# A binary residual block on eight cores: one residual add in eight moves from GpSimd to VectorE, in place in PSUM

## The chip, the cores and the metric

The kernel runs on the eight cores of one Trainium2 chip, all with the same program. Each core computes the whole first convolution of the block for itself, and its own 32 of the 256 channels of the second. The metric is the device time of the slowest core in microseconds (us), taken as the median of several runs.

## The reference, cut to what matters

32 images of 256 channels and 28 x 28 pixels. Two layers of a binary network, each a convolution of signs, a batch norm over all images, a residual add and a two-sided leaky function:

```python
def layer(x, alpha, beta, w, g, b, pos, neg):
    a = alpha * (sign((x - beta) / alpha) + beta)      # in effect
    out = batchnorm(conv3x3(a, binarize_weight(w)), g, b)
    out = out + x
    return pos * relu(out) - neg * relu(-out)
x1  = layer(x, alpha_a1, beta_a1, w1, g1, b1, pos1, neg1)
out = layer(x1, alpha_a2, beta_a2, w2, g2, b2, pos2, neg2)
```

The part that matters here is `out + x` of the first layer, for the upper 128 channels of some images.

## The kernel before, in words

The 256 channels are two halves of 128 partitions, `o = 0` (lower) and `o = 1` (upper). A core's channels are rolled so that its own 32 are the first partitions of the lower half.

The first phase (up to about 250 us) computes the first convolution for all images as integers in `conv`, and the sums for the batch norm. The second phase (about 270 to 430 us) goes once more over the images. For image `m` and half `o`:

- TensorE writes what the batch norm and the positions add to the result into the PSUM bank pair `prod[:, o]` (`spread`, L462 to L468, called by `finish_spread`, L518). For most upper halves it first adds the input x itself there, with two fp32 multiplications by the identity (`finish_input`, L506 to L516; each is recorded as two instructions, so L515 stands x4).
- VectorE scales `conv` and adds the PSUM bank: `normalize`, L938 to L947, into `late`. Each adds one to `fin_used`, and TensorE may write the bank again.
- GpSimd adds x to the lower half in `late` (`add_input`, L1155, the instruction L1159). In one image of four, `(m - 6) % 4 == 3`, so images 1, 5, ... 29, it adds x to the upper half too (L1163), and TensorE leaves it out (`upper_by_pool`, L230). GpSimd also makes box sums of the signs in three parts (`box_sums`, L1131 to L1153), the last of them (L1151) right after the adds of such an image.
- ScalarE takes two signs per half (`signs2`, L689 to L710): upper half first, but lower half first in the images where GpSimd adds the upper half. It begins image m only when `larger_sign(m - 2)` is done.
- VectorE takes the larger of the signs, three images later (`larger_sign`, L949, the instruction L951). These are the inputs of the second convolution, which TensorE works off between the spreads in pieces (`products2` L531, `channel_sums` L426, `spread2` L550).

The order of work is written out by hand: each engine has one loop over m, and `step = (m - 6) % 4` says what else it does in an iteration. VectorE's loop (L1069 to L1088) does, per image, `larger_sign(m - 3)`, `normalize(m, 0)`, something by step, `normalize(m, 1)`, something by step: at step 0 `own_branch` (L957) between the two and `own_maxout` (L961) behind them, at step 1 a copy of channel sums (L972), at step 2 `copy_z2` (L966), at step 3 `statistics2` (L982, the instructions L989) at the end, from image 13 on. The images 1, 5, ... 29 are those of step 3.

SP's queue (L351 to L366) loads each half of x three images ahead, as soon as the half buffer is free, and moves a core's own 32 channels to `x1(g)`. Its waits stand in one queue, so their order matters:

```python
for o in (0, 1) if upper_by_pool(m) else (1, 0):
    if o == 0:
        sp.wait_ge(x_added, m + 1)
    elif upper_by_pool(m):
        sp.wait_ge(upper_added, m // QUAD + 1)
    else:
        sp.wait_ge(fin_term, 2 * m + 2)
```

Of the kernel before, what the change touches and what calls it, by code (L numbers as in the profile page):

```python
# [16 lines left out]
IMAGES, CHANNELS, SIDE = 32, 256, 28  # L17
# [6 lines left out]
TILE = ROWS * SIDE  # L24
QUAD = 128 // OWN
QUADS = IMAGES // QUAD
# [16 lines left out]
Q_SLOTS, X_SLOTS, V_SLOTS = 10, 3, 4  # L43
# [30 lines left out]
def binary_resnet_block(nc, x, w1, w2, params, ident16, rows16, const32, out):  # L74
# [5 lines left out]
    with ctx:  # L80
# [8 lines left out]
        xs = sb("xs", [128, X_SLOTS, HALVES, PIX], fp32)  # L89
# [3 lines left out]
        late = sb("late", [128, V_SLOTS, HALVES, PIX], fp32)  # L93
# [73 lines left out]
        prod = ctx.enter_context(nc.psum_tensor("prod", [128, GROUPS, 2, 512], fp32))  # L167
# [59 lines left out]

            return prod[:, 1, 0, :] if g else term[:, 0, :]

        def upper_by_pool(m):  # L230

            return (m - START) % QUAD == QUAD - 1

# [15 lines left out]
        half_loaded = [[sem(f"half_loaded{o}{s}") for s in range(X_SLOTS)] for o in range(HALVES)]  # L249
# [32 lines left out]
        fin_term = sem("fin_term")  # L282
        fin_used = sem("fin_used")
        x_added = sem("x_added")
        upper_added = sem("upper_added")
# [36 lines left out]
        @block.sync  # L322
        def _(sp):
            part = FAN // W1_PARTS

            def load_x(n):
                sp.dma_start(xs[:, n % X_SLOTS, :, :].rearrange("p o f -> p (o f)"), x[n]).then_inc(
                    x_loaded[n % X_SLOTS], 16)

            def load_half(m, o):  # L330

                sp.dma_start(xs[:, m % X_SLOTS, o, :], x[m, :, o * PIX:(o + 1) * PIX]).then_inc(
                    half_loaded[o][m % X_SLOTS], 16)

            for o in range(HALVES):
                for c in range(W1_PARTS):
                    sp.dma_start(wraw[:, o, c * part:(c + 1) * part],
                                 w1[o * 128:(o + 1) * 128, c * part:(c + 1) * part]).then_inc(w1_loaded[o][c], 16)
            for k in range(X_SLOTS):
                load_x(k)  # L340
            sp.dma_start(w2raw, w2).then_inc(w2_loaded, 16)
            sp.dma_start(masks[:, :, :].rearrange("p a b -> p (a b)"), rows16[:, 128:].bitcast(fp16)).then_inc(masks_loaded, 16)
            for k in range(X_SLOTS, IMAGES):

                sp.wait_ge(q_ready, k - X_SLOTS + 1)
                load_x(k)
            sp.wait_ge(q_ready, IMAGES)
            for m in range(X_SLOTS):
                for o in (1, 0):
                    load_half(m, o)  # L350
            for m in range(IMAGES):  # L351
                g, j = m // QUAD, m % QUAD

                for o in (0, 1) if upper_by_pool(m) else (1, 0):
                    if o == 0:
                        sp.wait_ge(x_added, m + 1)
                    elif upper_by_pool(m):
                        sp.wait_ge(upper_added, m // QUAD + 1)
                    else:
                        sp.wait_ge(fin_term, 2 * m + 2)  # L360
                    if m + X_SLOTS < IMAGES:
                        load_half(m + X_SLOTS, o)


                sp.wait_ge(fin_used, 2 * (QUAD * g + 1) + 2)
                sp.dma_start(x1(g)[OWN * j:OWN * j + OWN, :], late[0:OWN, m % V_SLOTS, 0, :]).then_inc(own_moved[j], 16)  # L366
            for g in range(QUADS):
                sp.wait_ge(out_ready, g + 1)
                sp.dma_start(out[g], x1(g)).then_inc(out_stored, 16)
            sp.wait_ge(out_stored, 16 * QUADS)  # L370

        @block.tensor
        def _(pe):
# [144 lines left out]
            def finish_spread(m, o):  # L518
                if m == 0 and o == 0:
                    pe.wait_ge(place_ready, 3)  # L520
                if m == 1 and o == 0:
                    pe.wait_ge(place_ready, 4)
                if m:

                    pe.wait_ge(fin_used, 2 * m + o - 1)
                add = o == 1 and not upper_by_pool(m)
                if add and m:
                    finish_input(m)
                spread(prod[:, o, :, :], m, o, start=not add).then_inc(fin_term, 1)
# [103 lines left out]
        def _(act):  # L633
# [55 lines left out]
            def signs2(m):  # L689

                slot = m % V_SLOTS
                if m == 0:
                    act.wait_ge(maxout_ready, 1)
                    act.wait_ge(group_done, GROUPS * IMAGES)
                if m >= Q_SLOTS:
                    act.wait_ge(q2_used, (m - Q_SLOTS) // QUAD + 1)
                if m >= 2:
                    act.wait_ge(q2_ready, m - 1)
                for o in (0, 1) if upper_by_pool(m) else (1, 0):
                    if o == 0:  # L700
                        act.wait_ge(x_added, m + 1)
                    elif upper_by_pool(m):
                        act.wait_ge(upper_added, m // QUAD + 1)
                    else:
                        act.wait_ge(fin_used, 2 * m + 2)
                    nc.scalar.activation(inner(m)[:, o, :, :], late[:, slot, o, :].rearrange(rc, c=SIDE), ACT.Sign,  # L706
                                         bias=bias_sign[:, o:o + 1], scale=scale_pos[:, o:o + 1])
                    last = nc.scalar.activation(other_sign[:, m % 2, o * PIX:(o + 1) * PIX], late[:, slot, o, :],  # L708
                                                ACT.Sign, bias=bias_sign[:, o:o + 1], scale=scale_neg[:, o:o + 1])
                last.then_inc(signs_done, 1)  # L710
# [90 lines left out]
        def _(dve):  # L801
# [136 lines left out]
            def normalize(m, o):  # L938
                slot = m % V_SLOTS
                dve.wait_ge(fin_term, 2 * m + o + 1)  # L940
                if m >= V_SLOTS and o == 0:
                    old = m - V_SLOTS
                    dve.wait_ge(signs_done, old + 1)
                    dve.wait_ge(own_moved[old % QUAD], 16 * (old // QUAD + 1))
                stt(late[:, slot, o, :].rearrange("p (r c) -> p r c", r=2),  # L945
                    conv[:, m, o, :].rearrange("p (r c) -> p r c", r=2), scale[:, o:o + 1], prod[:, o, :, 0:TILE],
                    ALU.mult, ALU.add).then_inc(fin_used, 1)  # L947

            def larger_sign(m):  # L949
                dve.wait_ge(signs_done, m + 1)  # L950
                tt(inner(m), inner(m), other_sign[:, m % 2, :].rearrange("p (o r c) -> p o r c", o=HALVES, c=SIDE),  # L951
                   ALU.max).then_inc(q2_ready, 1)
# [10 lines left out]
            def copy_z2(g):  # L963
                dve.wait_ge(z2_done, g + 1)
                for r in range(2):
                    last = copy(z2(g)[:, TILE * r:TILE * r + TILE], z2_bank(g, r)[:, 0:TILE])  # L966
                last.then_inc(z2_copied, 1)
# [101 lines left out]
            for m in range(IMAGES + 3 * QUAD):  # L1069
                g, step = (m - START) // QUAD, (m - START) % QUAD  # L1070
                if 0 <= m - 3 < IMAGES:
                    larger_sign(m - 3)
                if m < IMAGES:
                    normalize(m, 0)
                if step == 0 and 0 <= g < QUADS:
                    own_branch(g)
                if step == 1 and 0 <= g < QUADS:
                    copy_channel_sums2(g)
                    if g == QUADS - 1:
                        last_box_sums()  # L1080
                if step == 2 and 0 <= g - 1 < QUADS - 1:
                    copy_z2(g - 1)
                if m < IMAGES:
                    normalize(m, 1)
                if step == 0 and 0 <= g < QUADS:
                    own_maxout(g)
                if step == 3 and 0 <= g - 1 < QUADS:
                    statistics2(g - 1)  # L1088
            norm_coefficients2()
            ts(diagonal, ident32, scale2, None, ALU.mult).then_inc(diagonal_ready, 1)  # L1090
# [14 lines left out]
        def _(pool):  # L1105
# [49 lines left out]
            def add_input(m):  # L1155
                slot = m % V_SLOTS
                pool.wait_ge(half_loaded[0][m % X_SLOTS], 16 * (m // X_SLOTS + 1))
                pool.wait_ge(fin_used, 2 * m + 1)
                tt(late[:, slot, 0, :], late[:, slot, 0, :], xs[:, m % X_SLOTS, 0, :], ALU.add).then_inc(x_added, 1)  # L1159
                if upper_by_pool(m):  # L1160
                    pool.wait_ge(half_loaded[1][m % X_SLOTS], 16 * (m // X_SLOTS + 1))
                    pool.wait_ge(fin_used, 2 * m + 2)
                    tt(late[:, slot, 1, :], late[:, slot, 1, :], xs[:, m % X_SLOTS, 1, :], ALU.add).then_inc(upper_added, 1)  # L1163

            for s in range(Q_SLOTS):
                nc.gpsimd.memset(q[:, s, :].bitcast(fp32), 0.0).then_inc(zeroed, 1)
# [92 lines left out]
```

## Time and profile before

| | |
|---|---|
| median of 3 runs | 452.75 us (452.35 to 453.96) |
| the profiled execution | 453.17 us |
| its span, first to last instruction, slowest core | 451.4 us (cores 447.5 to 451.4) |
| VectorE busy | 405.3 us, 90% |
| TensorE busy | 380.7 us, 84% |
| ScalarE busy | 341.3 us, 76% |
| GpSimd busy | 164.7 us, 36% |

A row of the timeline gives the start, the duration, the engine, the line of the kernel, the operation and its tiles, and in brackets the idle time ahead of it with the instruction that ended it. An instruction that has been dispatched and waits for something inside its engine counts as busy. L12 is line 12 of the kernel. VectorE is DVE in the rows, ScalarE ACT, GpSimd POOL, TensorE PE.

### The profile page before, as it was taken

How to read it: one execution, taken by the hardware profiler on the slowest of the kernel's cores; microseconds unless marked ns; L12 is line 12 of the kernel's file. 1: busy time of each engine (PE TensorE's matmuls, PEld its weight loads, DVE VectorE, ACT ScalarE, POOL GpSimd, SP SyncE). 2: the span in 40 equal slices, each digit the busy share in tenths (PEclk: the TensorE clock that was granted, in tenths of full speed). 3: DMA queues.
4: the chain of work that ended last, by engine and by line, in shares of the span. 5: the costliest groups of instructions: out<-in, count | busy, mean ns of one | idle time of the engine just before them, and what ended most of it. 6: DMA issues, size and time to landing. Idle time of an engine off the chain costs nothing.

```text
span 451.4 us, 8393 instructions; the slowest of 8 cores (447.5 to 451.4 us)
## 1 busy us (share of the span) xinstructions
PE 380.7 (84%) x3281; PEld 189.4 (42%) x3281; DVE 405.3 (90%) x622; ACT 341.3 (76%) x430; POOL 164.7 (36%) x145
## 2 busy tenths in 40 slices
PE   0299799999999999999999547799879989797962
PEld 0154354555555555555545212244434434343531
DVE  4679999989899898998989976899999999999586
ACT  1988778878788788887856538887979779796055
POOL 7003015240030401204021008558768577595022
PEclk9999899999999999999999855699998999997987
DMA  7976332332423423321060007786665766740006
GB/s 203 339 226 219 110 106 86 130 111 104 144 96 120 144 81 134 134 84 70 13 203 0 0 1 203 222 233 186 204 197 166 239 176 192 209 124 19 3 36 249
DMA packets 18279, 62.22 MB, mean 138 GB/s; under 512 B 2624, under 2 KB 3008, under 8 KB 18112
## 3 DMA queue, kind: packets, MB, share of 16 engines
q1 hardware_dynamic: 17664, 61.45, 43.2%
q8 instruction: 26, 0.43, 0.4%
q10 hardware_dynamic: 576, 0.24, 0.2%
q14 instruction: 13, 0.11, 0.1%
HBM read 55.26 MB, written 3.21 MB: 130 GB/s over the span
## 4 chain that ended last, share of the span: by engine, by line
PE 51%; DVE 24%; POOL 10%; issue 8%; ACT 3%; DMA 3%; SPq 1%; DVEq 0%; POOLq 0%; ACTq 0%
PE prod L500 37%; DVE late L945 6%; DVE q L951 3%; PE term L466 3%; PE prod L515 3%; DMA xs<-x 3%; DVE conv L961 3%; POOL late L1159 2%; PE prod L543 2%; POOL late L1163 2%; POOL hor L1147 2%; DVE late L900 1%; DVE late L915 1%; PE prod L452 1%; POOL box L1151 1%
## 5 line engine op out<-in xcount | busy, mean ns | idle before, releaser
L500 PE MATMUL prod<-q,w1t 128*128 128x392 f16 (+3 forms) x1152 | 204.4, 331 | 0.7 <-ACT w1t L728 0.6
L500 PEld LDWEIGHTS prod<-q,w1t 128*128 128x128 f16 x1152 | 107.4, 98 | 84.9 <-issue 14.1
L706 ACT ACTIVATE q<-late,small 128x784 f16<-128x784 f32 x64 | 66.2, 1035 | 24.0 <-DVE q L951 22.3
L1159 POOL TENSOR_TENSOR late<-late,xs 128x784 f32<-128x784 f32 x32 | 59.8, 1868 | 57.5 <-DVE late L945 56.5
L674 ACT ACTIVATE late<-prod 128x784 int16<-128x784 f32 x64 | 52.6, 823 | 27.8 <-PE prod L500 27.8
L1140 POOL TENSOR_TENSOR vert<-sums 128x420 f16<-128x420 f16 x8 | 7.3, 908 | 177.4 <-ACT sums L686 177.4
L945 DVE SCALAR_TENSOR_TENSOR late<-conv,small,prod 128x784 f32<-128x784 int16 x64 | 64.4, 1020 | 8.0 <-PE prod L466 7.9
L908 DVE TENSOR_TENSOR conv<-conv,late 128x1568 int16<-128x1568 int16 x64 | 66.7, 1042 | 0.1
L915 DVE SCALAR_TENSOR_TENSOR late<-conv,term 128x784 f32<-128x784 int16 x60 | 58.0, 966 | 9.5 <-PE term L466 7.9
L708 ACT ACTIVATE w1t<-late,small 128x784 f16<-128x784 f32 x64 | 65.7, 1027 | 0.0
L900 DVE SCALAR_TENSOR_TENSOR late<-late,prod 128x784 int16<-128x784 int16 x64 | 61.8, 966 | 3.6 <-ACT late L674 3.5
L679 ACT ACTIVATE late<-late 128x784 f32<-128x784 f32 x64 | 54.4, 850 | 3.7 <-DVE late L915 3.7
L642 ACT ACTIVATE q<-xs,small 128x1568 f16<-128x1568 f32 x32 | 54.0, 1687 | 0.7 <-DMA xs<-x 0.7
L515 PE MATMUL prod<-xs,c 128*128 128x392 f32 x96 | 45.0, 599 | 4.5 <-DVE late L945 4.5
L543 PE MATMUL prod<-q,w2t 128*32 128x378 f16 (+3 forms) x792 | 40.9, 347 | 3.2 <-DVE conv L966 3.2
L951 DVE TENSOR_TENSOR q<-q,w1t 128x1568 f16<-128x1568 f16 x32 | 41.4, 1294 | 0.7 <-ACT w1t L708 0.7
L674 ACT ACTIVATE conv<-prod 128x784 int16<-128x784 f32 x32 | 26.4, 824 | 15.8 <-PE prod L500 15.8
L466 PE MATMUL prod<-box,place 64*128 64x392 f16 x136 | 24.2, 368 | 12.0 <-DVE late L945 10.4
L900 DVE SCALAR_TENSOR_TENSOR conv<-conv,prod 128x784 int16<-128x784 int16 x32 | 30.9, 967 | 0.1
L515 PEld LDWEIGHTS prod<-xs,c 128*128 128x128 f32 x96 | 18.9, 218 | 21.3 <-DVE late L945 9.3
L543 PEld LDWEIGHTS prod<-q,w2t 128*32 128x32 f16 x792 | 20.0, 101 | 18.2 <-issue 6.4
L466 PE MATMUL term<-box,place 64*128 64x392 f16 x120 | 20.6, 339 | 3.8 <-DVE late L915 3.8
(164 smaller groups left out, 379.0 us busy)
## 6 DMA issues: line engine op xcount, KB each, us to landing
xs<-x SPq DMA_DIRECT2D x32, 784.0 KB, 4.5
xs<-x SPq DMA_DIRECT2D x64, 392.0 KB, 4.4
conv<-late SPq DMA_DIRECT2D x32, 98.0 KB, 3.8
out<-conv SPq DMA_DIRECT2D x8, 392.0 KB, 2.5
conv<-w SPq DMA_DIRECT2D x6, 384.0 KB, 8.5
conv<-w SPq DMA_DIRECT2D x1, 1152.0 KB, 17.7
c<-const ACTq DMA_DIRECT2D x1, 128.0 KB, 10.1
masks<-rows SPq DMA_DIRECT2D x1, 98.0 KB, 17.3
```

Of the source, the lines that this page charges most:

```text
L466: last = nc.tensor.matmul(bank[:, r, 0:TILE], place[part, n % QUAD, o, :], box[part, n // QUAD, :], start=start, stop=True)
L500: last = nc.tensor.matmul(prod[:, i, r, 0:TILE].rearrange(rc, c=SIDE)[:, part[0], part[1]], w1c[:, GROUP_CHUNKS * i + c, :], window(n, h, ...
L515: nc.tensor.matmul(prod[:, 1, r, 0:TILE], ident32, xs[:, m % X_SLOTS, 1, TILE * r:TILE * r + TILE], start=True, stop=False)
L543: last = nc.tensor.matmul(z2_bank(g, r)[OWN * j:OWN * j + OWN, 0:TILE].rearrange(rc, c=SIDE)[:, part[0], part[1]], w2t[:, h, tap, :], wind ...
L674: nc.scalar.activation(to.rearrange("p (r c) -> p r c", r=2), prod[:, i, :, 0:TILE], ACT.Copy, scale=1.0 / PACK).then_inc(upper_ready, 1)
L706: nc.scalar.activation(inner(m)[:, o, :, :], late[:, slot, o, :].rearrange(rc, c=SIDE), ACT.Sign, bias=bias_sign[:, o:o + 1], scale=scale_ ...
L708: last = nc.scalar.activation(other_sign[:, m % 2, o * PIX:(o + 1) * PIX], late[:, slot, o, :], ACT.Sign, bias=bias_sign[:, o:o + 1], scal ...
L900: stt(to.rearrange("p (r c) -> p r c", r=2), up.rearrange("p (r c) -> p r c", r=2), -PACK, prod[:, i, :, 0:TILE], ALU.mult, ALU.add).then_ ...
L908: tt(whole, whole, hl[:, n % 2, i - 1, :, :].rearrange("p o f -> p (o f)"), ALU.add).then_inc(ready, 1)
L915: stt(z[:, o, :].rearrange("p (r c) -> p r c", r=2), conv[:, n, o, :].rearrange("p (r c) -> p r c", r=2), 1.0, bank[:, :, 0:TILE], ALU.mul ...
L945: stt(late[:, slot, o, :].rearrange("p (r c) -> p r c", r=2), conv[:, m, o, :].rearrange("p (r c) -> p r c", r=2), scale[:, o:o + 1], prod ...
L1159: tt(late[:, slot, 0, :], late[:, slot, 0, :], xs[:, m % X_SLOTS, 0, :], ALU.add).then_inc(x_added, 1)
```

## The change

In images 1, 5, ... 29, GpSimd no longer adds x to the upper half. VectorE adds it to the spread in PSUM, in place (`add_upper`), before its `normalize(m, 1)` reads the bank; a semaphore stands between the two. `upper_added` now counts this VectorE instruction. In these images SP and ScalarE take the upper half first, as in all others; ScalarE waits for `normalize`, SP still for `upper_added`. Where there is a `statistics2` at step 3 and an image is left, it moves between the add and `normalize(m, 1)`.

```diff
-        def upper_by_pool(m):
+        def upper_by_vector(m):
             return (m - START) % QUAD == QUAD - 1
...
-                for o in (0, 1) if upper_by_pool(m) else (1, 0):
+                for o in (1, 0):
                     if o == 0:
                         sp.wait_ge(x_added, m + 1)
-                    elif upper_by_pool(m):
+                    elif upper_by_vector(m):
                         sp.wait_ge(upper_added, m // QUAD + 1)
...
-                add = o == 1 and not upper_by_pool(m)
+                add = o == 1 and not upper_by_vector(m)
...
-                for o in (0, 1) if upper_by_pool(m) else (1, 0):
+                for o in (1, 0):
                     if o == 0:
                         act.wait_ge(x_added, m + 1)
-                    elif upper_by_pool(m):
-                        act.wait_ge(upper_added, m // QUAD + 1)
                     else:
                         act.wait_ge(fin_used, 2 * m + 2)
...
+            def add_upper(m):
+
+                dve.wait_ge(fin_term, 2 * m + 2)
+                dve.wait_ge(half_loaded[1][m % X_SLOTS], 16 * (m // X_SLOTS + 1))
+                tt(prod[:, 1, :, 0:TILE], xs[:, m % X_SLOTS, 1, :].rearrange("p (r c) -> p r c", r=2), prod[:, 1, :, 0:TILE],
+                   ALU.add).then_inc(upper_added, 1)
...
                 if step == 2 and 0 <= g - 1 < QUADS - 1:
                     copy_z2(g - 1)
+                if m < IMAGES and upper_by_vector(m):
+                    add_upper(m)
+                if step == 3 and 0 <= g - 1 < QUADS and m < IMAGES:
+                    statistics2(g - 1)
                 if m < IMAGES:
+                    if upper_by_vector(m):
+                        dve.wait_ge(upper_added, m // QUAD + 1)
                     normalize(m, 1)
                 if step == 0 and 0 <= g < QUADS:
                     own_maxout(g)
-                if step == 3 and 0 <= g - 1 < QUADS:
+                if step == 3 and 0 <= g - 1 < QUADS and m >= IMAGES:
                     statistics2(g - 1)
...
                 tt(late[:, slot, 0, :], late[:, slot, 0, :], xs[:, m % X_SLOTS, 0, :], ALU.add).then_inc(x_added, 1)
-                if upper_by_pool(m):
-                    pool.wait_ge(half_loaded[1][m % X_SLOTS], 16 * (m // X_SLOTS + 1))
-                    pool.wait_ge(fin_used, 2 * m + 2)
-                    tt(late[:, slot, 1, :], late[:, slot, 1, :], xs[:, m % X_SLOTS, 1, :], ALU.add).then_inc(upper_added, 1)
```

## Rows read from the trace of the kernel before

**Rows 1.** The page: TensorE's granted clock, in tenths, in 40 slices of 11.3 us.

```profile
PEclk9999899999999999999999855699998999997987
```

**Rows 2.** Busy us of each engine (instructions) in 20 us, clock, DMA share, GB/s.

```profile
380.00:400.00 20.00, 17.46 (x260) 8.06 (x252) 20.00 (x22) 16.79 (x19) 15.02 (x10) 1.00 0.67 199
```

**Rows 3.** Timeline of VectorE, 379 to 391 us (start us, us, engine, line, operation).

```profile
379.20 1.96 DVE L945 SCALAR_TENSOR_TENSOR late<-conv,small,prod 128x784 f32<-128x784 int16 x2
381.09 1.03 DVE L989 BATCH_NORM_STATS2 zst<-conv 128x6 f32<-128x392 f32 x2
382.03 1.55 DVE L951 TENSOR_TENSOR q<-q,w1t 128x1568 f16<-128x1568 f16 x1
383.51 1.02 DVE L945 SCALAR_TENSOR_TENSOR late<-conv,small,prod 128x784 f32<-128x784 int16 x1
384.45 1.29 DVE L957 TENSOR_SCALAR conv<-conv,small 128x784 f32<-128x784 f32 x1
385.66 1.02 DVE L945 SCALAR_TENSOR_TENSOR late<-conv,small,prod 128x784 f32<-128x784 int16 x1
386.60 2.68 DVE L961 SCALAR_TENSOR_TENSOR conv<-conv,prm 128x784 f32<-128x784 f32 x1
389.21 0.96 DVE L951 TENSOR_TENSOR q<-q,w1t 128x1568 f16<-128x1568 f16 x1
390.09 1.02 DVE L945 SCALAR_TENSOR_TENSOR late<-conv,small,prod 128x784 f32<-128x784 int16 x1
```

**Rows 4.** VectorE's lines L945, L957, L961: count, duration min/median/max in ns.

```profile
L945 DVE SCALAR_TENSOR_TENSOR late<-conv,small,prod x64: 1012/1019/1031, 269.9 to 410.0; 128x784 f32<-128x784 int16 x64
L957 DVE TENSOR_SCALAR conv<-conv,small x8: 624/1288/1294, 293.0 to 417.3; 128x784 f32<-128x784 f32 x8
L961 DVE SCALAR_TENSOR_TENSOR conv<-conv,prm x8: 1033/2680/2694, 295.3 to 417.9; 128x784 f32<-128x784 f32 x8
```

**Rows 5.** Timeline of GpSimd, 379 to 392 us.

```profile
379.95 0.86 POOL L1148 TENSOR_TENSOR sums<-vert,masks 128x392 f16<-128x392 f16 x1
380.88 1.87 POOL L1159 TENSOR_TENSOR late<-late,xs 128x784 f32<-128x784 f32 x1
382.70 2.60 POOL L1163 TENSOR_TENSOR late<-late,xs 128x784 f32<-128x784 f32 x1
385.27 1.26 POOL L1151 TENSOR_TENSOR box<-hor,sums 128x392 f16<-128x392 f16 x1
386.61 1.85 POOL L1159 TENSOR_TENSOR late<-late,xs 128x784 f32<-128x784 f32 x1
391.26 1.86 POOL L1159 TENSOR_TENSOR late<-late,xs 128x784 f32<-128x784 f32 x1 [2.80 <-DVE late L945]
```

**Rows 6.** Timeline of VectorE, 422 us: the second waits for the first by semaphore.

```profile
422.55 0.36 DVE L979 TENSOR_TENSOR sums<-vert,masks 128x392 f16<-128x392 f16 x1
422.95 0.36 DVE L980 TENSOR_TENSOR box<-hor,sums 128x392 f16<-128x392 f16 x1
```

**Rows 7.** Timeline of VectorE, 290 to 308 us, around images 5 and 9.

```profile
290.13 1.98 DVE L951 TENSOR_TENSOR q<-q,w1t 128x1568 f16<-128x1568 f16 x1
...
295.27 1.55 DVE L961 SCALAR_TENSOR_TENSOR conv<-conv,prm 128x784 f32<-128x784 f32 x1
...
307.11 2.50 DVE L951 TENSOR_TENSOR q<-q,w1t 128x1568 f16<-128x1568 f16 x1
```

**Rows 8.** Timeline of TensorE: images 2, 6, 26, 28, and the end.

```profile
273.85 2.95 PE L515 MATMUL prod<-xs,c 128*128 128x392 f32 x4 [0.48 <-DVE late L945]
...
293.94 0.34 PE L466 MATMUL prod<-box,place 64*128 64x392 f16 x2
...
381.90 1.58 PE L515 MATMUL prod<-xs,c 128*128 128x392 f32 x4
...
391.17 0.34 PE L466 MATMUL prod<-box,place 64*128 64x392 f16 x2 [1.40 <-DVE late L945]
...
413.44 5.93 PE L543 MATMUL prod<-q,w2t 128*32 128x392 f16 x72 [3.18 <-DVE conv L966]
```

## The prediction

> **What bounds the kernel now.** I first read the page's clock line: in the second phase, from 270 us on, the granted TensorE clock is low only until about 290 us [rows 1]. Then the busy times of 380 to 400 us: VectorE 20.00 of 20 us, TensorE 17.46, ScalarE 16.79, GpSimd 15.02 [rows 2]. So VectorE sets the pace, four images every 18.5 us. An added VectorE instruction looks like pure loss, and it must be asked what VectorE is doing in those 20.00 us.
>
> The timeline answers that [rows 3]. `normalize` (L945) always takes 1.02 us, whatever GpSimd does: 1012 to 1031 ns over 64 of them [rows 4]. But L957 takes 0.62 us at best and 1.29 in the middle, L961 1.03 at best and 2.68 in the middle [rows 4], and `larger_sign` (L951) is 0.96 in one row and 1.55 in another [rows 3]. The long ones all stand beside a GpSimd instruction. GpSimd's L1159 of 386.61 ends at 388.46, and L961, which began at 386.60, ends at 389.28: 0.82 us later, about its own undisturbed length [rows 3, 5]. L951 of 382.03 ends at 383.58, 0.83 after the L1159 that ended at 382.75. It works the other way too: L1163 ends at 385.30, 1.72 after that L951, where an undisturbed add takes 1.84. So L951, L957 and L961 on one side and GpSimd's instructions on the other run one at a time; who is first finishes, the other waits. L945, which reads one operand from PSUM, takes no part. Per four images VectorE thus waits, in image 26 alone, 0.59 us in L951, 0.67 in L957 and 1.65 in L961: 2.9 us that the rows call busy.
>
> **The change, part by part.** Call images 1, 5, ... 29 marked (eight). In each, GpSimd loses one add (L1163) and VectorE gains one, in place in PSUM.
>
> *Price of the new add.* No row shows VectorE writing PSUM. Nearest is L945: same 784 columns, one operand from SBUF, one from PSUM: 1.02 us, 0.94 from start to start, since the next starts 0.08 before the end [rows 3, 4]. Lower bound 0.54 (L957 undisturbed, less 0.08), upper bound 2.6 (L961 behind GpSimd). I take 0.94. Where `normalize` must wait for it at once (images 1, 5, 9), the start-to-start is 1.06: L980, which waits for L979 by semaphore, starts 0.04 after L979's end [rows 6]. From image 13 on, the moved `statistics2` (0.94) stands between the two, so that wait costs nothing; without it, it would cost 0.12.
>
> *A normal group, images 25 and 26* [rows 3, 5]. Before: second `normalize` of 25 at 380.14, the next group's L951 at 389.21: 9.07 us. After: add 380.14, statistics 381.08, `normalize` 382.02, L951 382.96. GpSimd's L1159 ends at 382.75 and its box add L1151 now follows at 382.70; undisturbed it should last 0.86 like L1148 [rows 5], to 383.56. L951 waits for that and ends 0.83 later, 384.39; the next starts at 384.31, 0.80 later than now (383.51). There it turns: GpSimd's L1159 of image 26, no longer queued behind L1163 and L1151, can start only 0.15 after `normalize` ends (391.26 against 391.11), thus at 385.48. L957 starts at 385.25, is first, takes 0.62 and frees VectorE at 385.79. L1159 ends 1.72 after it, at 387.59. `normalize` 385.79, L961 386.73 to 388.41 (0.82 after 387.59), next L951 at 388.34. Gain **0.87 us**, for images 13, 17, 21, 25, 29: 4.35.
>
> *Image 9.* There are no statistics, and L951 (307.11, 2.50 us) waits till 308.78 for GpSimd anyway [rows 7]. Add and semaphore bring it to 308.17, still early, so the add is hidden; without this cover it would cost 1.06. The second half then gains 0.80 + 0.87 = **1.67**.
>
> *Image 5.* L951 (290.13) waits for a GpSimd add till 291.28; with the added 1.06 it starts at 291.19, so this is hidden too. L957 gains nothing, as `normalize` of image 6 waits for the spread that TensorE starts at 293.94 [rows 8]. L1159 ends about 295.31, so L961 of 295.27 runs at its 1.03 instead of 1.55: **0.52**.
>
> *Image 1.* Here TensorE waits for `normalize` before its four fp32 matmuls, 2.95 us at the granted 0.5 clock (1.2 GHz) [rows 1, 8]. Nothing hides the add: a loss of **1.06**.
>
> *The rest, each at nothing.* TensorE issues the same instructions. Its L515 for image 26 will wait for the later `normalize` (383.04, now 381.90), take 1.58, and its spread 0.34 [rows 8]: ready near 385.1, VectorE asks at 385.79; without that 0.7 it would be late next. The spread that the add itself waits for is issued long before. ScalarE's order flips for marked images; it starts them behind L951 and has 3.2 us spare per 20 [rows 2]. On SP's queue the wait for the marked upper half becomes the first of its image: `upper_added` comes at about 381.2, not 385.3, then the wait for `x_added`, so neither load nor the following move of x1 is later, and no transfer is added. On GpSimd's queue, the box adds come 1.7 us earlier, ending TensorE's wait for them. At the end TensorE waits 3.18 us for VectorE's copy [rows 8], so what VectorE gains is passed on.
>
> **Sum:** +1.06 - 0.52 - 1.67 - 4.35 = -5.5 us. The profiled execution took 453.17 us (span 451.4, 1.8 around it), so 447.7; the median of the runs is 0.4 lower, so **447.2**.
>
> A rule bears on the unmeasured add: "SBUF — State Buffer" of the Trainium skill (section "SBUF: two separate sides") says that VectorE contends with GpSimd for a port pair when an instruction has two SBUF inputs or runs in a 2-port mode. By this, the add, with one input in PSUM, stays outside, and the sum stays -5.5; the 64 rows of L945 agree. "VectorE: DVE Perf Modes" (section "The DRAIN you can't avoid") says a semaphore between instructions costs nothing extra; by that image 1 would cost 0.94 and the sum be -5.6, but the trace's L979 and L980 speak for a small cost.
>
> **Rivals.**
> *Slower: L957 loses its race.* If GpSimd's L1159 of image 26 takes the turn ahead of L957 (it decides when it starts before 385.33, where I give it 385.48), L957 waits for its whole length: L1159 385.48 to 387.32, L957 ends 0.44 later as it now does behind L1163 (385.30, 385.74), `normalize` 387.68, L961 388.62, next L951 389.56: 0.35 worse than now. Five groups +1.75, image 9 0.80 - 0.35 = 0.45 gained, image 5 0.55 lost, image 1 1.06: +2.9 us, **455.7**. For it: the margin is 0.15 us, and L961 lost at 386.60 against 386.61. Against: L961 could only begin when `normalize` ended at 386.68, so it came second. The page "SBUF — State Buffer" (same section) calls this an exclusive lock held for the whole instruction by the one that starts first; by it the outcome hangs on that order alone, as in the rows.
> *The add is caught.* If its SBUF operand makes it take turns, it waits in group 25 for L1148 (ends 380.81), ends at 381.70 and delays L1159 to 383.42; `normalize` of 26 starts at 384.98. Gains shrink to 0.20 for five, 1.0 and 0.5: -1.4 us, **451.4**. Against: L945.
> *TensorE at half clock.* If the longer wait before L515 lowers the clock in some groups, spreads come late there. One whole group's L515 at 2.95 instead of 1.58 costs up to 1.4 us; three such groups give **451**, against it that TensorE now waits 1.40 us in one piece elsewhere in each group at clock 1.00 [rows 2, 8].
> *L951 is first.* If the three instructions ahead are 0.21 us shorter in all, L951 takes the turn before L1151 and nothing of the add remains in five groups: 4.0 more, **443.2**.
> *The change does nothing:* it can't be; eight adds visibly move. A zero net would be a sum of the above.
>
> **Chances.** Forecast 0.61 (445.5 to 450), L951 first 0.06, add caught 0.11, half clock 0.10 (half of it beyond 450.5), race lost 0.12. No change means within 0.5% (450.5 to 455.0), about what a measurement of this kernel can tell. Faster: 0.61 + 0.06 + 0.05 + 0.02 = 0.74; same: 0.09 + 0.05 = 0.14; slower 0.12. The range takes in both middle rivals, leaves out the race and most of "L951 first": **444.5 to 452.2**.
>
> **What would show it.** Eight new VectorE instructions of about 1.02 us reading xs and PSUM; L961 with a median near 1.7 instead of 2.68; L957 at 0.62; L1163 gone, L1151 of 0.86; a period of 17.6 instead of 18.5 us; image 6 reached without delay beyond image 1's 1.06. Wrong would be: L957 near 2.3 (race lost), an add of 1.6 beside GpSimd (caught), L945 waiting for L466 in every group (TensorE).

## The result and the profile after

The changed kernel takes **446.38 us** (446.06 to 446.93) against 453.02 for the kernel before: ratio 0.986, 95% interval 0.984 to 0.988. The forecast was 447.2, in a range of 444.5 to 452.2. A repeat on another chip (the run copy_later below, whose edit had no effect) gave 445.32, ratio 0.983 (0.981 to 0.986). All medians here are of executions in the kernels' fast state; one execution of run 7 (465.23 us) and one of run 8 (451.99 us) fell in a slower one and are left out.

VectorE is as full as before (the busy times of 20 us, columns as in [rows 2]; this and all rows of the changed kernel are of its slowest core, number 2):

```profile
380.00:400.00 20.00, 17.73 (x232) 8.21 (x236) 20.00 (x23) 16.22 (x18) 11.88 (x9) 1.00 0.64 189
```

It has 23 instructions in the 20.00 us where it had 22, and GpSimd stands at 11.88 instead of 15.02. The timeline of VectorE over images 25 and 26 answers to [rows 3] (L943 is `normalize`, L951 the new add, L994 the statistics, L956 `larger_sign`, L962 `own_branch`, L966 `own_maxout`):

```profile
376.51 1.02 DVE L943 SCALAR_TENSOR_TENSOR late<-conv,small,prod 128x784 f32<-128x784 int16 x1
377.45 0.97 DVE L951 TENSOR_TENSOR prod<-xs,prod 128x784 f32<-128x784 f32 x1
378.33 1.02 DVE L994 BATCH_NORM_STATS2 zst<-conv 128x6 f32<-128x392 f32 x2
379.28 1.01 DVE L943 SCALAR_TENSOR_TENSOR late<-conv,small,prod 128x784 f32<-128x784 int16 x1
380.21 1.57 DVE L956 TENSOR_TENSOR q<-q,w1t 128x1568 f16<-128x1568 f16 x1
381.70 1.02 DVE L943 SCALAR_TENSOR_TENSOR late<-conv,small,prod 128x784 f32<-128x784 int16 x1
382.64 0.62 DVE L962 TENSOR_SCALAR conv<-conv,small 128x784 f32<-128x784 f32 x1
383.18 1.02 DVE L943 SCALAR_TENSOR_TENSOR late<-conv,small,prod 128x784 f32<-128x784 int16 x1
384.12 1.70 DVE L966 SCALAR_TENSOR_TENSOR conv<-conv,prm 128x784 f32<-128x784 f32 x1
385.74 0.96 DVE L956 TENSOR_TENSOR q<-q,w1t 128x1568 f16<-128x1568 f16 x1
```

And GpSimd's, which answers to [rows 5] (L1170 is the lower add, L1159 and L1162 are parts of the box sums, the last of them called the box add below):

```profile
377.25 0.86 POOL L1159 TENSOR_TENSOR sums<-vert,masks 128x392 f16<-128x392 f16 x1
378.20 1.87 POOL L1170 TENSOR_TENSOR late<-late,xs 128x784 f32<-128x784 f32 x1
380.01 0.94 POOL L1162 TENSOR_TENSOR box<-hor,sums 128x392 f16<-128x392 f16 x1
382.89 2.09 POOL L1170 TENSOR_TENSOR late<-late,xs 128x784 f32<-128x784 f32 x1 [1.95 <-DVE late L943]
```

Read them side by side. The new add (377.45) is issued in the middle of GpSimd's L1159 and neither of the two is longer than alone. `larger_sign` (380.21) waits for the box add, which ends at 380.95, and ends 0.83 later. `own_branch` (382.64) starts 0.25 ahead of GpSimd's lower add and takes its bare 0.62. The lower add ends at 384.98, 1.72 behind `own_branch`; `own_maxout` ends 0.84 after it, at 385.82, having waited 0.67 instead of 1.65 us. From the second row (where `normalize` stood before) to the next group's `larger_sign` it is 8.29 us; it was 9.07. The durations over all groups (count, min/median/max in ns) answer to [rows 4]:

```profile
L951 DVE TENSOR_TENSOR prod<-xs,prod x8: 964/968/972, 273.6 to 395.2; 128x784 f32<-128x784 f32 x8
L962 DVE TENSOR_SCALAR conv<-conv,small x8: 612/616/623, 294.8 to 413.1; 128x784 f32<-128x784 f32 x8
L966 DVE SCALAR_TENSOR_TENSOR conv<-conv,prm x8: 1027/1692/1697, 297.1 to 413.7; 128x784 f32<-128x784 f32 x8
```

On TensorE, the wait ahead of the fp32 matmuls of image 26 is there, and harmless; the wait at the end is shorter and, unlike in [rows 8], the 72 matmuls behind it run at full speed (3.12 us at a granted clock of 1.00; 5.93 us before):

```profile
380.39 1.55 PE L515 MATMUL prod<-xs,c 128*128 128x392 f32 x4 [1.09 <-DVE late L943]
...
409.22 3.12 PE L543 MATMUL prod<-q,w2t 128*32 128x392 f16 x72 [2.21 <-DVE conv L971]
```

The granted clock of the slowest core there, before and after (it is the third number from the right, behind TensorE's busy time and its instructions):

```profile
414.00:416.00 2.00, 2.00 (x28) 0.50 0.00 0
```

```profile
410.00:412.00 2.00, 2.00 (x56) 1.00 0.00 0
```

Where the time went, from the timelines of VectorE on all eight cores (medians over the cores, counted from the start of the first `normalize` to the end of each `own_maxout`; the last row goes to the start of the last statistics instruction):

| us | before | after | difference | forecast |
|---|---|---|---|---|
| to the first `own_maxout` (images 0 to 6) | 26.10 | 25.81 | -0.29 | +0.54 |
| to the second (image 9's group) | 18.48 | 16.83 | -1.65 | -1.67 |
| to the seventh (five groups) | 92.44 | 88.54 | -3.90 | -4.35 |
| from the eighth to the last statistics | 8.30 | 6.65 | -1.65 | 0 |

The four differences sum to -7.5, near what the cores' own median spans did (449.4 to 441.5 us). The slowest core, which the time goes by, gained less: its span went from 451.4 to 444.3, 7.1 less, and the profiled execution is the fastest of the four of the changed kernel, so 6.6 stay between the medians.

### The profile page after: what moved, and what is told of

The parts are those of the page before. It is cut to its first block and busy times, and to the rows that moved or that the text cites. A ratio compares the mean times of both kernels' runs of the same rounds, so it can differ in the third digit from the quotient of the medians.

```text
span 444.3 us, 8401 instructions; the slowest of 8 cores (440.4 to 444.3 us)
## 1 busy us (share of the span) xinstructions
PE 377.3 (85%) x3281; PEld 188.4 (42%) x3281; DVE 400.1 (90%) x630; ACT 341.9 (77%) x430; POOL 145.3 (33%) x137
## 5 line engine op out<-in xcount | busy, mean ns | idle before, releaser
L1170 POOL TENSOR_TENSOR late<-late,xs 128x784 f32<-128x784 f32 x32 | 61.3, 1914 | 71.9 <-DVE late L943 71.4
L943 DVE SCALAR_TENSOR_TENSOR late<-conv,small,prod 128x784 f32<-128x784 int16 x64 | 64.9, 1020 | 8.2 <-PE prod L466 8.1
L515 PE MATMUL prod<-xs,c 128*128 128x392 f32 x96 | 43.7, 584 | 11.0 <-DVE late L943 10.9
L956 DVE TENSOR_TENSOR q<-q,w1t 128x1568 f16<-128x1568 f16 x32 | 40.1, 1253 | 0.7 <-ACT w1t L706 0.7
L543 PE MATMUL prod<-q,w2t 128*32 128x378 f16 (+3 forms) x792 | 37.7, 327 | 2.2 <-DVE conv L971 2.2
L674 ACT ACTIVATE conv<-prod 128x784 int16<-128x784 f32 x32 | 26.4, 824 | 16.1 <-PE prod L500 16.1
L515 PEld LDWEIGHTS prod<-xs,c 128*128 128x128 f32 x96 | 18.6, 215 | 28.4 <-DVE late L943 19.9
L543 PEld LDWEIGHTS prod<-q,w2t 128*32 128x32 f16 x792 | 19.1, 96 | 15.1 <-issue 3.9
```

The lines of the kernel that those rows point to most:

```text
L515: nc.tensor.matmul(prod[:, 1, r, 0:TILE], ident32, xs[:, m % X_SLOTS, 1, TILE * r:TILE * r + TILE], start=True, stop=False)
L543: last = nc.tensor.matmul(z2_bank(g, r)[OWN * j:OWN * j + OWN, 0:TILE].rearrange(rc, c=SIDE)[:, part[0], part[1]], w2t[:, h, tap, :], wind ...
L674: nc.scalar.activation(to.rearrange("p (r c) -> p r c", r=2), prod[:, i, :, 0:TILE], ACT.Copy, scale=1.0 / PACK).then_inc(upper_ready, 1)
```

## The experiments

Ratios are to the kernel before on the same chip. "Period" is the time between two `own_maxout` in a middle group: 18.5 us before, 17.7 after. The code shown is cut to what matters.

**1. The new add left out** (no_vector_add).

```diff
-                tt(prod[:, 1, :, 0:TILE], xs[:, m % X_SLOTS, 1, :].rearrange("p (r c) -> p r c", r=2), prod[:, 1, :, 0:TILE],
-                   ALU.add).then_inc(upper_added, 1)
...
-                        dve.wait_ge(upper_added, m // QUAD + 1)
```

SP then waits in these images for `fin_term`, as in all others.

> The changed kernel without the add that VectorE makes in place in PSUM (eight images lack x in the upper half; everything else stays). Theory of turns (VectorE's L951, L957, L961 of before and GpSimd's instructions run one at a time, and most of the new add lies in time that VectorE would wait anyway): image 1 gains 1.0 us, image 9 nothing, because larger_sign of image 10's iteration waits for GpSimd's add either way; in the five groups from image 13 on larger_sign arrives before GpSimd's box add and goes first, so 0.9 us each (period 16.8 instead of 17.7 us). Together 5.4 us less than the changed kernel's 446.4: 441.0, ratio to the kernel before 0.974. Rival (each VectorE instruction costs its own time, 0.9 to 1.0 us in all eight images): 7.4 us less, 439.0, and image 9's group gets shorter by 1.0 like the others.

Measured: 442.81 us, ratio 0.977 (0.975 to 0.978). The period is 16.8 us, and image 9's group takes 16.8 us with the add and without: there the add is free, as the theory of turns says and its rival doesn't. The total is 1.8 us above the expected 441.0. Half of that is the stretch from the eighth `own_maxout` to the last statistics, 7.5 us here, 0.8 more than in the changed kernel (run 9 deals with it); the other half is image 1, where 1.0 was expected and the medians of the first stretch, 25.8 us in both, show nothing (see run 7).

**2. GpSimd's add left out** (no_pool_add), of the kernel before.

```diff
-                    tt(late[:, slot, 1, :], late[:, slot, 1, :], xs[:, m % X_SLOTS, 1, :], ALU.add).then_inc(upper_added, 1)
```

The waits of SP and ScalarE for `upper_added` become those of the other images.

> The kernel before without GpSimd's eight upper adds (eight images lack x in the upper half), and nothing in their place; ScalarE's and SP's order and the place of the statistics stay as before. GpSimd is busy only 36% of the span, so by its load alone nothing should move: 453.0 (rival: idle engine, 0 to 1 us, through TensorE's wait for the box adds of 0.75 us per group). Theory of turns: each removed add frees about 0.7 us in L957, 1.0 in L961 and 0.6 to 0.9 in L951: a period of 16.8 instead of 18.5 us, in all 11 to 12.5 us less, 441 to 442, ratio 0.974, the same within 0.5 us as the changed kernel without its VectorE add. If the other order of ScalarE and SP or the moved statistics have a share of their own, these two differ by more than 1 us.

Measured: 442.52 us, 0.976 (0.975 to 0.978), period 16.8. Eight instructions of an engine that is 36% busy, of 1.84 us each where nothing disturbs them, cost the kernel 10.7 us. By the medians over the cores 8.4 of them lie in the five middle groups and 1.7 in image 9's. Runs 1 and 2 agree within 0.3 us, so the new order on ScalarE and SP and the place of the statistics have no share that can be seen.

**3. GpSimd's add kept beside VectorE's** (pool_add_kept), in images 5, 9, ... 29, its result unused.

```diff
+                if upper_by_vector(m) and m > 1:
+                    pool.wait_ge(x_added, m + 1)
+                    pool.wait_ge(fin_used, 2 * m + 2)
+                    tt(spare(0, 1), late[:, slot, 0, :], late[:, slot, 0, :], ALU.add).then_inc(doubled, 1)
```

> The changed kernel, with a GpSimd add of the same size (two fp32 operands from SBUF, 784 columns) into a dead buffer in images 5, 9, ... 29, after normalize of the upper half, where the old add stood. Nothing waits for it. Theory of turns: L957's successor waits for it again (1.3 instead of 0.62 us) and L961's successor for the lower add queued behind it (2.6 to 2.7 instead of 1.7): +1.0 us in each of six or seven groups, 452 to 454, ratio 0.998 to 1.003, so the whole gain is given back by an instruction that nobody waits for. Rival (the gain came from the data path: the upper half ready earlier for ScalarE, TensorE and SP): 446.4 to 447, since all of these waits stay as in the changed kernel.

Measured: 452.93 us, 0.9993 (0.998 to 1.001), period 18.4. The whole gain is given back, by an instruction that nobody waits for. About 4.8 us of it are given back in image 9's and the middle groups, and 1.7 us at the end, where TensorE waits 2.88 us and its clock falls again (see "The end" below). `own_branch` (L963 here) and `own_maxout` (L967), as durations over the groups:

```profile
L963 DVE TENSOR_SCALAR conv<-conv,small x8: 620/911/918, 295.1 to 418.2; 128x784 f32<-128x784 f32 x8
L967 DVE SCALAR_TENSOR_TENSOR conv<-conv,prm x8: 1034/2684/2697, 297.4 to 418.8; 128x784 f32<-128x784 f32 x8
```

`own_maxout` is back at 2.68 us. `own_branch` waits 0.3 and not 0.67 as expected: the kept add (L1175) starts later than the old one did, so `larger_sign` goes ahead of it, and the queue behind it (box add L1163, lower add L1171) delays the lower add just as much:

```profile
384.17 2.09 POOL L1175 TENSOR_TENSOR conv<-late 128x784 f32<-128x784 f32 x1 [0.39 <-DVE late L944]
386.23 1.26 POOL L1163 TENSOR_TENSOR box<-hor,sums 128x392 f16<-128x392 f16 x1
387.57 1.85 POOL L1171 TENSOR_TENSOR late<-late,xs 128x784 f32<-128x784 f32 x1
```

**4. `own_branch` behind `normalize(m, 1)`** (branch_late), so that GpSimd's lower add is ahead of it.

```diff
-                if step == 0 and 0 <= g < QUADS:
-                    own_branch(g)
                 if step == 1 and 0 <= g < QUADS:
...
                 if step == 0 and 0 <= g < QUADS:
+                    own_branch(g)
                     own_maxout(g)
```

> The changed kernel with own_branch moved behind normalize(m, 1), directly ahead of own_maxout. All work stays. Theory of turns, with the race of the prediction lost on purpose: GpSimd's lower add of image 26 has started (0.15 us after normalize(m, 0)) when own_branch is issued, so own_branch takes 1.5 to 1.7 us instead of 0.62 and own_maxout then 1.03 instead of 1.69: +0.4 to +0.5 us per group, 449 in all (ratio 0.991). Rival (no such turns; only order): 446.4, own_branch stays at 0.62.

Measured: 449.63 us, 0.993 (0.990 to 0.995), period 18.1, so +0.4 a group.

```profile
L962 DVE TENSOR_SCALAR conv<-conv,small x8: 621/1595/1609, 297.3 to 416.5; 128x784 f32<-128x784 f32 x8
L966 DVE SCALAR_TENSOR_TENSOR conv<-conv,prm x8: 1033/1034/1035, 298.0 to 417.2; 128x784 f32<-128x784 f32 x8
```

The same 0.62 us instruction takes 1.60 when it is issued behind GpSimd's add instead of 0.25 us ahead of it.

**5. The statistics in their old place** (statistics_after).

```diff
-                if step == 3 and 0 <= g - 1 < QUADS and m < IMAGES:
-                    statistics2(g - 1)
...
-                if step == 3 and 0 <= g - 1 < QUADS and m >= IMAGES:
+                if step == 3 and 0 <= g - 1 < QUADS:
```

> The changed kernel with statistics2 in its old place, behind normalize(m, 1), so that normalize waits at once for the add's semaphore. Theory of turns: the wait costs 0.12 us, but larger_sign behind it waits for GpSimd's box add anyway (1.57 us in the changed kernel, 1.45 expected here), so the period stays 17.7 us and the time 446.4 (0 to +0.3). Rival (the moved statistics matter): the five waits add 0.6 us, 447.0, or, if TensorE's wait of 1.1 us for the upper normalize ahead of L515 is on the path, the time falls by up to 1 us a group.

Measured: 444.85 us, 0.982 (0.980 to 0.985); the repeat of the changed kernel on the same chip took 445.32, so no difference. The period is 17.7. On VectorE's timeline the wait for the semaphore appears between L951 and L943, and `larger_sign` (L956) is shorter by it:

```profile
358.11 0.97 DVE L951 TENSOR_TENSOR prod<-xs,prod 128x784 f32<-128x784 f32 x1
359.11 1.03 DVE L943 SCALAR_TENSOR_TENSOR late<-conv,small,prod 128x784 f32<-128x784 int16 x1
...
361.00 1.43 DVE L956 TENSOR_TENSOR q<-q,w1t 128x1568 f16<-128x1568 f16 x1
```

Start to start is 1.00 us instead of 0.88, and 1.43 + 0.12 makes 1.55: the 0.12 comes out of the wait for GpSimd.

**6. The copy made later** (copy_later).

```diff
                 if step == 2 and 0 <= g - 1 < QUADS - 1:
+                    if m == IMAGES + 2:
+                        for c in range(2):
+                            nc.vector.bn_stats(wst[:, c, :], z2(0)[:, TILE * c:TILE * c + TILE])
                     copy_z2(g - 1)
```

> The changed kernel with two more bn_stats of 392 columns (0.95 us together, their result unused) on VectorE just ahead of the copy that TensorE waits for at its end (2.21 us in the changed kernel, 3.19 in the kernel before). Theory that the end's unforecast gain of 1.6 us is TensorE's clock: the wait is about 3.15 us again, the granted clock falls to 0.5 behind it, the 72 matmuls take 4.4 to 5.9 us instead of 3.12 and the time grows by 2.2 to 3.0 us, to about 449. Rival (the 1.6 us come from something else in the changed order): 0.95 us more, 447.3, and the 72 matmuls stay at 3.12.

The condition never holds (the last copy is made at m = IMAGES), so this is the changed kernel once more: 445.32 us, 0.983. It serves as the repeat that runs 5 and 7 are held against.

**7. Image 1 by GpSimd again** (first_by_pool).

```diff
-            return (m - START) % QUAD == QUAD - 1
+            return (m - START) % QUAD == QUAD - 1 and m != 1
+
+        def upper_by_pool(m):
+
+            return m == 1
```

with the old waits of SP and ScalarE and the old GpSimd add for that image.

> The changed kernel, but image 1's upper half is added by GpSimd as before (the other seven by VectorE). Theory: in image 1 nothing hides VectorE's add (1.06 us between the two normalizes), so from normalize of image 0 to own_maxout of image 6 this takes 1.0 us less on cores with the same clock: 445.4. As the clock there rises at different moments on different cores, 0 to 1.5 us less. Rival (the add is hidden there too, by the loads of x): 446.4.

Measured: 444.54 us, 0.982 (0.979 to 0.984), 0.8 less than the repeat; the intervals of the two ratios overlap. The traces say more about the first stretch, from the first `normalize` to the end of the first `own_maxout`. In the five profiles in which VectorE adds in image 1 and nothing else is changed there (the changed kernel, runs 5, 6, 8 and 9) the eight cores take 25.8 to 27.4 us, with medians of 25.8 to 26.6 and the longest at 27.4 each time. In the four in which it doesn't (runs 1, 2, 7 and 11) they take 24.6 to 26.4, with medians of 25.6 to 25.8 and the longest at 26.0 to 26.4. So the add costs the longest core about 1.0 us, near the forecast 1.06; the medians move by 0 to 1.0 us, as the clock rises at another moment on each core.

**8. A better place for the box add** (box_add_late).

```diff
+                if step == 1 and 0 <= g - 1 < QUADS - 1:
+                    pool.wait_ge(q2_ready, min(m - 2, IMAGES))
+                    box_sums(QUADS + g - 1, 2)
                 if m < IMAGES:
                     add_input(m)
-                if step and 0 <= g < QUADS - 1:
+                if step in (1, 2) and 0 <= g < QUADS - 1:
                     box_sums(QUADS + g, step - 1)
...
-                if step == 1 and 0 <= g - 1 < QUADS:
-                    spread2(g - 1, (0, 1) if g - 1 < QUADS - 1 else (1,))
+                if step == 1 and g - 1 == QUADS - 1:
+                    spread2(g - 1, (1,))
+                if step == 2 and 0 <= g - 1 < QUADS - 1:
+                    spread2(g - 1)
```

> The changed kernel with GpSimd's box add moved from the end of step 3 to step 1 of the next group, after larger_sign there and ahead of the lower add, where GpSimd stood idle; TensorE's spread2 moves from step 1 to step 2 for that. All work stays. Theory of turns: larger_sign at step 0 then takes 0.97 instead of 1.57 us, and the box add meets no VectorE instruction that takes turns, so the period is 17.1 instead of 17.7 us in five or six groups: 443 to 444, ratio 0.979. Rivals: the larger_sign of step 2 now waits longer, because the lower add is pushed back behind the box add (period 17.7 or more, 446.4 or slower); or TensorE becomes late with the spread for the upper normalize of image 26 (its slack of 0.65 us shrinks to 0.05).

Measured: 442.86 us, 0.977 (0.975 to 0.980). The period is 17.14 us. On VectorE (L958 is `larger_sign`, L979 the copy of channel sums):

```profile
359.75 0.96 DVE L958 TENSOR_TENSOR q<-q,w1t 128x1568 f16<-128x1568 f16 x1
...
366.75 0.59 DVE L979 CAST vert<-term 128x420 f16<-128x420 f32 x1 [0.18 <-POOL box L1164]
...
368.21 1.23 DVE L958 TENSOR_TENSOR q<-q,w1t 128x1568 f16<-128x1568 f16 x1
```

The `larger_sign` of step 0 is down to its bare 0.96 from 1.57. Neither rival came true, and this beats the kernel before by 2.3% and the repeat of the changed kernel on the same chip by 2.5 us.

**9. The copy made later, at the right place** (copy_later_2): as run 6, with `m == IMAGES`.

> The edit of copy_later at the place where it takes effect (image index 32, where the last copy for TensorE stands; at 34 it was never issued, so copy_later was a repeat of the changed kernel). Theory that the end's unforecast gain of 1.6 us is TensorE's clock: its wait is about 3.15 us again instead of 2.2, the granted clock falls to 0.5, the 72 matmuls behind it take 4.4 to 5.9 us instead of 3.12, and from the last own_maxout on it takes 2.2 to 3.0 us more. Rival: 0.95 us more and the 72 matmuls stay at 3.12.

Measured: 448.96 us, 0.991 (0.989 to 0.993). Two instructions of 0.95 us together cost 3.6 us against the repeat, on another chip (3.4 us if the ratios are compared). TensorE's timeline on the slowest core, and the busy time of TensorE in two windows with its granted clock (third number from the right):

```profile
410.44 4.79 PE L543 MATMUL prod<-q,w2t 128*32 128x392 f16 x72 [3.14 <-DVE conv L971]
```

```profile
405.00:408.00 3.00, 2.30 (x58) 1.00 0.03 5
...
412.00:414.00 2.00, 2.00 (x32) 0.50 0.00 0
```

From the seventh `own_maxout` to the last statistics it takes 20.5 us instead of 17.9, 2.6 more (the medians over the cores; 0.25 of it lies ahead of the eighth `own_maxout`, 2.35 behind it). That is the 0.95 of the two instructions and the 1.67 by which the 72 matmuls are longer, 4.79 instead of 3.12 us, at a granted clock that falls to 0.50, which is 1.2 instead of 2.4 GHz. The rest of the 3.6 us is not explained.

**10. The add with both operands in SBUF** (add_in_sbuf).

```diff
-                tt(prod[:, 1, :, 0:TILE], xs[:, m % X_SLOTS, 1, :].rearrange("p (r c) -> p r c", r=2), prod[:, 1, :, 0:TILE],
-                   ALU.add).then_inc(upper_added, 1)
+                upper = late[:, m % V_SLOTS, 1, :]
+                tt(upper, upper, xs[:, m % X_SLOTS, 1, :], ALU.add).then_inc(upper_added, 1)
```

called behind `normalize(m, 1)` and the statistics; ScalarE waits for it.

> The changed kernel, but VectorE adds x to the upper half in late, behind normalize and the statistics, so with both operands in SBUF, instead of in place in PSUM; ScalarE waits for this add in marked images. Same number and size of instructions, GpSimd unchanged. Theory of turns: such an add takes turns. In a group it is issued while GpSimd's lower add runs, ends 0.83 us behind it, and the box add, which has waited, goes next and holds up larger_sign: add near 1.5 to 1.7 us, larger_sign 1.7 us or more, period 18.3 to 18.6 instead of 17.7 us; in image 9's group likewise; 450 to 452 in all. Rival (operand place does not matter, only which engine adds): 446.4, the add at 1.0 us.

Measured: 452.13 us, 0.997 (0.996 to 0.999), period 18.4. VectorE (L954 is the add, L958 `larger_sign`), then GpSimd's box add:

```profile
364.05 1.55 DVE L954 TENSOR_TENSOR late<-late,xs 128x784 f32<-128x784 f32 x1
365.52 1.69 DVE L958 TENSOR_TENSOR q<-q,w1t 128x1568 f16<-128x1568 f16 x1
```

```profile
364.73 1.65 POOL L1162 TENSOR_TENSOR box<-hor,sums 128x392 f16<-128x392 f16 x1
```

The add ends at 365.60, the box add, which waited for it, at 366.38, `larger_sign`, which waited for that, at 367.21. From start to start the add takes 1.47 us here and 0.88 in PSUM, and `larger_sign` 1.69 instead of 1.57: together the 0.7 us by which the period grew, so that ScalarE's wait for the add, the other thing that this edit changes, has no visible share in it. The same sum on the same engine is worth 6.6 us in PSUM and one here.

**11. All together** (combined): runs 7 and 8, and

```diff
-                dve.wait_ge(box_ready, QUADS + g)
+                dve.wait_ge(pool_step, 3 * QUADS + g)
+                if g == QUADS - 1:
+                    dve.wait_ge(box_ready, QUADS + g)
```

> box_add_late and first_by_pool together, and the copy of channel sums (L977 in the changed kernel) waiting for GpSimd's last read of its target instead of for the box add, except in the last group, where it still waits for both. Theory: in box_add_late that copy waited 0.18 us for the box add in each group, which goes: the period is 17.0 instead of 17.15 us, and image 1 gives 0.2 to 1.0 us: 441.5 to 442.5, ratio 0.975 to 0.977. Rival: what the copy no longer waits, the next larger_sign waits for the lower add instead (its row 1.23 grows to 1.4), so the period stays at 17.15 and only image 1's part is left.

Measured: 442.54 us, 0.976 (0.974 to 0.978), period 17.14: the rival. The 0.18 us is gone from the copy, and `larger_sign` behind it waits longer, 1.50 instead of 1.23:

```profile
369.14 1.50 DVE L964 TENSOR_TENSOR q<-q,w1t 128x1568 f16<-128x1568 f16 x1
```

## Why the prediction was right, and where not

**What VectorE's full 20.00 us hold** was read rightly: runs 2 and 3 show that GpSimd's add costs the kernel its price through waits that the rows call busy, and runs 2 and 5 that the order on ScalarE and SP and the place of the statistics have no visible share.

**The new add** was put at 1.02 us, 0.94 from start to start; it took 0.97 and 0.88. That it stays outside the turns was taken from L945 and from the page "SBUF — State Buffer" of the Trainium skill (section "SBUF: two separate sides"). The trace agrees: all eight adds last 964 to 972 ns, each beside an instruction of GpSimd, and run 10, with two SBUF inputs, takes 1.55. The wait for its semaphore was priced at 0.12 us and costs 0.12: in run 5 the next instruction waits for it and starts 1.00 us after the add, without the wait 0.88. "VectorE: DVE Perf Modes" of the Trainium skill (section "The DRAIN you can't avoid") has it at nothing; in this trace it isn't.

**A middle group** gains 0.78 us instead of 0.87. The second half came to the hundredth (4.04 us from the first `normalize` of image 26 to the next group's `larger_sign`, 4.03 forecast). The first half was 4.25 instead of 4.17: the undisturbed box add was sized at 0.86 by its neighbour L1148 and took 0.94 (its own shortest in the kernel before was 0.92), and VectorE waits for its end. The shorter add gained nothing, since it lies in that wait. Over five groups that is 0.4 us.

**Image 9's group** gained 1.65, forecast 1.67, and run 1 shows that the add is free there.

**Images 1 to 6** were forecast at +0.54. That was worked out for a core whose clock rises late. The longest of the eight cores bears it out: 26.9 us before, 27.4 in all five profiles with VectorE's add there, +0.5, and 26.4 in run 7, where only image 5's 0.52 is gained. But the clock rises at another moment on each core (at 278 us on core 0 after, at 288 on core 2), and the median over the cores moved by -0.3. The term was given to the whole kernel, though it holds for the latest cores alone.

**The end** was the step that failed: "what VectorE gains is passed on". It was passed on with 1.65 us on top. TensorE's wait there shrank from 3.18 to 2.21 us: the 72 matmuls ahead of it start 3.0 us after the last `normalize` ahead of `own_maxout` in both kernels, while the copy that TensorE waits for comes 4.6 us after the end of `own_maxout`, which is 0.98 us shorter. In the profile after the clock doesn't fall behind the wait. The rows before had shown the fall: the slice of 406 to 418 us in [rows 1] has the clock at 7, and the 72 matmuls of [rows 8] take 5.93 us; the prediction read the clock as low only until about 290 us. Run 9 restores a wait of 3.14 and with it the matmuls at half clock (4.79 us), and run 3 a wait of 2.88, with 4.59 to 4.79 us for them on all eight cores. At 1.32 us (run 8) they take 3.12 to 3.15 on all eight. Between, the wait's length isn't all: after 2.20 us they take 4.79 on four cores of run 1 and about 3.12 on all of the changed kernel, after 2.32 us 4.67 to 4.79 on four cores of run 2 and about 3.12 on all of run 5, after 2.62 us about 3.12 on all of run 4. What decides there stays open, and so the 1.65 us are in part luck: in run 1 half of them are gone at the same wait, by the medians over the cores.

**The rivals.** The race was where it was thought to be: GpSimd's add came 0.17 us after `normalize` ended, and `own_branch` won in all groups. Losing it in place was priced at 1.2 us a group, which no run shows; run 4, in which `own_branch` stands behind `normalize` and so waits less, costs 0.43. "L951 is first" did not come true by 0.2 us (`larger_sign` is issued at 380.21, the box add at 380.01). With the add gone (run 1) it does, and the period is 0.9 us shorter; 0.8 was forecast for it. The caught add is run 10: 452.1, beside a forecast of 451.4 for a like case. TensorE at half clock didn't occur in the middle; its wait before L515 is 1.09 us at a clock of 1.00.

The forecast of 447.2 and the 446.4 agree partly by offset: the five middle groups gained 0.45 us less than said, the first and last stretch 2.5 us more by the profiles' medians over the cores, and about 1 us of that doesn't reach the slowest core's time.

## What to carry to other kernels

An engine that is busy in 20.00 of 20 us isn't necessarily working: hold each instruction's median against its minimum, and look at what the other engine that shares SBUF access does at its start and end. Work moved from GpSimd to a full VectorE can shorten the whole, if the moved instruction reads one operand from PSUM (and so takes no turn) and falls into time that VectorE waits anyway. Then order is worth as much as amount: 0.25 us of head start decided 1 us in an instruction (0.4 us a group), and moving one 0.9 us add of GpSimd to a free stretch, with the matmuls that read it, gained another 0.57 us a group. Last, look at the waits of TensorE that get shorter: part of the gain here came from a clock that no longer fell behind one.

## What the runs showed of the hardware

In these profiles L951 and L961 of before, and L956 and L966 after, ended 0.82 to 0.86 us after the GpSimd instruction that they waited for, whatever they waited; `own_branch` (L957 of before) ended 0.42 to 0.44 after. A GpSimd add of 784 columns that waits ended 1.72 us after VectorE's instruction, the box add 0.78. Where both engines had something waiting, they alternated: in run 10 the add, the box add and `larger_sign` follow each other so, in run 3 the kept add, `own_branch` and the box add. VectorE writes a 128x784 fp32 sum into PSUM in 0.97 us, 0.05 less than `normalize` takes from PSUM to SBUF. TensorE's granted clock fell to 0.5 behind waits of 2.88 to 3.19 us on every core (the kernel before, runs 3 and 9), and behind waits of 2.2 to 2.33 us on some cores and not on others.
